# A four-instruction copy on VectorE: a reduce over one element against a plain copy

## The chip, the core and the metric

The kernel runs on one core of one Trainium2 chip. The core has five engines that work side by side and meet through semaphores: TensorE (PE in the profile; its weight loads are PEld), VectorE (DVE), ScalarE (ACT), GpSimd (POOL) and SyncE (SP), which here only issues transfers. The metric is the time of one execution on the device in microseconds (us). The profile rows give times from the start of the program's span.

## The reference

The program computes six sublayers one after the other on x, 64 sequences of 64 rows of 256 numbers, each of the form x = layernorm(x + f(x)). The change lies in the second, a cross-attention. Cut to what matters:

```python
q = rms_norm((x @ wq), q_norm_w)            # 16 heads of 128
k = rms_norm((x @ wk), k_norm_w)            # 4 heads of 128
k_ctx = rms_norm((ctx @ wk_ctx), k_norm_w)
q, k = rope(q), rope(k)
k_full, v_full = concat(k_ctx, k), concat(v_ctx, v)     # each key head serves 4 query heads
scores = einsum(q, k_full) / sqrt(128) + causal_mask
out = einsum(softmax(scores), v_full) @ wo
x = layernorm(x + out)
```

`rms_norm(x, w)` is x * rsqrt(mean(x*x) + eps) * w, one factor for each row and head.

## The kernel before, in words

Each sublayer is one block with a program for each engine. The cross-attention block (`cross_attention_block`, tiles and semaphores named `b_...`) makes 32 turns of 128 rows, that is two sequences of 64 rows. A turn has six projected units (context keys KC, keys K, and four groups of query heads Q to Q+3) and four groups of attention G. The engines' programs are written out by hand: `turn(new, mid, old)` lists on each engine what it does for the newest turn of rows, the one before and the oldest, so that three turns of rows are in work at once. Every engine carries out its list in order, and waits on semaphores inside it. The order of the lists and the semaphores set the order of all work.

The keys are normalised directly. The queries are not: their factor is applied later as the scale of the exponential. What happens to it, in the order of the data:

- VectorE sums the squares (`sum_squares`, L873) into `ss`.
- GpSimd turns the sums into factors `rms` (`rsqrt_q01` and `rsqrt_q23`: a TENSOR_SCALAR at L1087 and a power at L1089). The second of these releases the semaphore `rms_ready[3]`.
- VectorE, in `spread_q` (L908), waits for `rms_ready[3]` and lays the factors out in `q_scale` as the scores need them. The rows of `rms` are (sequence b, row), while the scores of one group put two heads h on the two halves of the partitions. So there are four instructions, one for each pair of h and b: source on the 64 partitions from b*64, destination on the 64 partitions from h*64, 8 numbers for each partition. They have no wait among them.
- VectorE then does `low_o(mid, 3)` (L839) and `maximum(new, 0)`: the row maximum of the first group's scores (L891), and at L896 the shift, minus the maximum times `q_scale`, which reads `mx` and `q_scale`, both in the core's SBUF.
- ScalarE's `exponent` (L1020) uses shift and `q_scale`; four ACTIVATE instructions make a group's probabilities and sums and release `exp_ready[g]`.
- TensorE's `scores(mid, 1)` (L725, L730) waits for `exp_ready[0]`, since all groups of scores share one bank of PSUM.

On GpSimd the power at L1089 is followed, with no further waiting in a steady turn, by `add(new, Q + 1, 0)` and, at the head of the next turn's list, `add(mid, Q + 2, 1)`: two additions of 128x512 numbers at L1079, from SBUF to SBUF. Then comes `add(mid, Q + 3, 0)`, which waits for VectorE's `rope(mid, Q + 3, ...)` (L860 and L865). That is the first item of VectorE's next turn, right behind the shift at L896. TensorE's `turn_unit(mid, Q + 3)` (L714) in turn waits for this third addition.

Of the kernel before, what the change touches and what calls it, by code (L numbers as in the profile page):

```python
# [18 lines left out]
ALU = mybir.AluOpType  # L19
ACT = mybir.ActivationFunctionType  # L20
AX = mybir.AxisListType
# [3 lines left out]
S = 64  # L25
# [483 lines left out]
def cross_attention_block(nc, sh):  # L509
# [14 lines left out]
    KC, K, Q = 0, 1, 2  # L524
    NU = 2 + G
    VC, V = NU, NU + 1
    BANK = (0, 1, 2, 0, 1, 2, 0, 1)
    with ExitStack() as ctx:
        looped = []

        def sb(name, shape, dt=F32):
            return ctx.enter_context(nc.sbuf_tensor("b_" + name, shape, dt))
# [31 lines left out]
        rms = sb("rms", [128, NU, R])  # L564
        q_scale = sb("q_scale", [128, G, 2, 2])
# [56 lines left out]
        def this(i):  # L622
            return nth(i, 1, 1)

        def last(i):
            return nth(i, 1, 0)
# [183 lines left out]
        def _(dve):  # L810
# [89 lines left out]
            def spread_q(i):  # L900

                if i is None:
                    return
                dve.wait_ge(rms_ready[3], this(i))
                dve.wait_ge(exp_ready[G - 1], last(i))
                for h in range(2):
                    for b in range(2):
                        op = dve.tensor_reduce(q_scale[h * S:(h + 1) * S, :, :, b],  # L908
                                               rms[b * S:(b + 1) * S, Q:NU, :].rearrange("p g (a h) -> p g a h", h=2)[:, :, :, h].unsqueeze(3),
                                               AX.X, ALU.max)  # L910
                op.then_inc(q_scale_ready, 1)

            def invert(i, g):
# [9 lines left out]
            def turn(new, mid, old):  # L923
# [25 lines left out]
                sum_squares(new, Q + 2)  # L949
                rope(new, Q + 1, 0, K, False)  # L950
                spread_q(new)
                low_o(mid, 3)
                maximum(new, 0)
# [1844 lines left out]
```

## Time and profile before

| what | value |
|---|---|
| time, median of 3 runs (lowest to highest) | 3075.78 us (3073.8 to 3078.49) |
| time of the profiled execution | 3075.78 us |
| its span | 3073.7 us |
| TensorE busy in the span (weight loads) | 90% (77%) |
| VectorE, ScalarE, GpSimd busy | 62%, 43%, 41% |
| the cross-attention's turns | about 770 to 1700 us |

Busy shares are averages over six sublayers with different limits. A line of "who waited" names the last releaser; a wait costs the kernel time only if the engine that waits is the one that the stage is bound by. Records of GpSimd are rougher than those of the others. The timeline view merges neighbours of one line into one row with a count, and gives the start, the length from the first start to the last end, and in brackets an idle time ahead.

### The profile page before, as it was taken

What the parts mean: (1) busy time and instruction counts of PE and PEld (TensorE: products, weight loads), DVE (VectorE), ACT (ScalarE), POOL (GpSimd) and SP (SyncE); (2) the same over time, 40 slices, a digit from 0 to 9 for tenths busy, and PEclk for the clock granted to TensorE, in tenths of its full rate; (3) what the DMA queues carried; (4) which work ended last, traced back from release to release, by engine and by line L of the source; (5) the groups of instructions that cost most, each with busy time, mean ns of one, the idle gap of its engine ahead of it and who ended that gap; (6) DMA issues with size and microseconds to landing.
All of it is one profiled execution on the core that took longest, in us unless ns stands there. A gap on an engine that the chain in (4) does not pass through costs nothing. (4 is left out here: it accounts for less than half of the span.)

```text
span 3073.7 us, 64555 instructions
## 1 busy us (share of the span) xinstructions
PE 2769.3 (90%) x23444; PEld 2367.3 (77%) x23444; DVE 1909.2 (62%) x4027; ACT 1333.6 (43%) x3154; POOL 1263.3 (41%) x1605
## 2 busy tenths in 40 slices
PE   6999999995999999999999799958999999599994
PEld 6888888884788889888888678846777777377773
DVE  5555555554777777777777344435777676366656
ACT  2222222222666666666666322213333333266656
POOL 3111111112676776776776011113444444234434
PEclk9999999997999999999999899977888888799996
DMA  3000000002000000000000100010000000100001
GB/s 135 7 7 7 3 7 7 7 0 93 6 3 5 4 4 5 3 5 5 3 5 2 42 0 0 0 37 8 12 7 7 10 8 0 38 29 24 24 11 59
DMA packets 42647, 49.10 MB, mean 16 GB/s; under 512 B 4176, under 2 KB 33744, under 8 KB 42064
## 3 DMA queue, kind: packets, MB, share of 16 engines
q1 hardware_dynamic: 42576, 48.16, 4.8%
q8 instruction: 44, 0.72, 0.1%
q14 instruction: 27, 0.22, 0.0%
HBM read 35.57 MB, written 4.19 MB: 13 GB/s over the span
## 5 line engine op out<-in xcount | busy, mean ns | idle before, releaser
L1079 POOL TENSOR_TENSOR b_rows<-b_rows,b_swapped 128x512 f32<-128x512 f32 x160 | 204.4, 1286 | 60.3 <-DVE b_swapped L865 60.3
L1020 ACT ACTIVATE b_probs<-bank,b_shift,b_q_scale 128x128 f32<-128x128 f32 x512 | 228.5, 461 | 0.5
L46 PE MATMUL bank<-a_xT,a_wq 128*128 128x256 f32 x512 | 150.8, 295 | 49.6 <-DVE a_xT L371 49.6
L505 POOL TENSOR_TENSOR a_probs<-a_probs,a_rs 128x512 f32<-128x512 f32 x64 | 66.9, 1045 | 307.0 <-DVE a_rs L404 299.8
L1126 POOL TENSOR_TENSOR b_probs<-b_probs,b_rs 128x512 f32<-128x512 f32 x128 | 133.3, 1042 | 132.9 <-DVE b_rs L917 129.6
L1089 POOL TENSOR_TENSOR b_rms<-b_rms,sh_minus_half 128x8 f32<-128x8 f32 (+1 forms) x128 | 169.8, 1327 | 10.7
L873 DVE TENSOR_REDUCE b_ss<-b_squares 128x4 f32<-128x512 f32 x192 | 125.3, 681 | 73.9 <-ACT b_squares L995 73.9
L124 POOL TENSOR_SCALAR sh_rstd<-sh_meanvar 128x2 f32<-128x2 f32 (+1 forms) x80 | 17.9, 223 | 344.6 <-DVE sh_meanvar L116 265.3
L46 PE MATMUL bank<-b_wo,b_oT 128*128 128x256 f32 x512 | 150.6, 294 | 1.4 <-DVE b_oT L839 1.4
L46 PE MATMUL bank<-a_wo,a_oT 128*128 128x256 f32 x512 | 147.1, 287 | 0.0
L47 PE MATMUL bank<-a_xT,a_wq 128*128 128x256 f32 x512 | 145.5, 284 | 0.0
L48 PE MATMUL bank<-b_wo,b_oT 128*128 128x256 f32 x512 | 145.5, 284 | 0.0
L48 PE MATMUL bank<-a_xT,a_wq 128*128 128x256 f32 x512 | 145.4, 284 | 0.0
L47 PE MATMUL bank<-b_wo,b_oT 128*128 128x256 f32 x512 | 145.4, 284 | 0.0
L47 PE MATMUL bank<-a_wo,a_oT 128*128 128x256 f32 x512 | 143.5, 280 | 0.0
L48 PE MATMUL bank<-a_wo,a_oT 128*128 128x256 f32 x512 | 143.3, 280 | 0.0
L379 DVE TENSOR_TENSOR a_qT<-bank,a_cos 128x256 f32<-128x256 f32 x256 | 95.3, 419 | 72.6 <-PE bank L48 72.6
L2611 ACT COPY d_pT<-bank 128x512 f32<-128x512 f32 x128 | 75.0, 586 | 150.6 <-PE bank L2309 150.1
L46 PEld LDWEIGHTS bank<-a_xT,a_wq 128*128 128x128 f32 x512 | 98.8, 193 | 51.5 <-issue 25.9
L1007 ACT COPY b_qT<-bank 128x512 f32<-128x512 f32 x128 | 75.2, 588 | 140.4 <-PE bank L714 140.4
L1287 DVE TENSOR_TENSOR c_h<-c_silu,bank 128x512 f32<-128x512 f32 x64 | 44.0, 687 | 147.7 <-PE bank L48 146.7
L730 PE MATMUL bank<-b_kT,b_qT 128*128 128x128 f32 x1024 | 135.2, 275 | 0.0
(350 smaller groups left out, 9186.7 us busy)
## 6 DMA issues: line engine op xcount, KB each, us to landing
a_xT_in<-in_xT SPq DMA_DIRECT2D x16, 256.0 KB, 2.7
sh_x<-in_x SPq DMA_DIRECT2D x1, 4096.0 KB, 24.9
b_ctx_in<-in_ctxT SPq DMA_DIRECT2D x32, 128.0 KB, 2.0
d_x_in<-sh_x SPq DMA_DIRECT2D x16, 256.0 KB, 2.3
e_x_in<-sh_x SPq DMA_DIRECT2D x16, 256.0 KB, 2.3
e_cT<-in_ctxT SPq DMA_DIRECT2D x32, 128.0 KB, 2.5
out<-sh_x SPq DMA_DIRECT2D x16, 256.0 KB, 2.1
a_qT<-in_L_attn_Wq SPq DMA_DIRECT2D x1, 2048.0 KB, 8.6
```

Source lines behind the costliest of these rows:

```text
L46: pe.matmul(out, left[0], right[0], start=start, stop=False)
L47: pe.matmul(out, left[0], right[1], start=False, stop=False)
L48: return pe.matmul(out, left[1], right[0], start=False, stop=stop)
L379: last = dve.tensor_tensor(qT[:, g, :, 2 * u + hh, :], bA[u][:, hh * T2:(hh + 1) * T2].rearrange("p (b q) -> p b q", b=NB), cos_b, ALU.mult)
L730: op = pe.matmul(bS[:, o:o + 128], qT[:, g, b, 2 * p:2 * p + 2, :].rearrange("p h q -> p (h q)"), kT[:, g, b].rearrange("p a k -> p (a k)" ...
L873: dve.tensor_reduce(ss[:, unit, :], squares[:, unit % 2, :].rearrange("p (h e) -> p h e", h=R), AX.X, ALU.add).then_inc(summed[unit], 1)
L1007: op = act.copy(qT[:, unit - Q].rearrange("p b h q -> p h b q"), src)
L1020: op = act.activation(probs[:, g % 2, keys], bS[:, keys], ACT.Exp, bias=shift[:, g % 2, a:a + 1], scale=q_scale[:, g, a // 2, a % 2:a % 2 ...
L1079: pool.tensor_tensor(rows[:, unit, :], rows[:, unit, :], swapped[:, half, :], ALU.add).then_inc(added[unit], 1)
L1089: pool.tensor_tensor(ms, ms, sh.minus_half[:, 0:n], ALU.pow).then_inc(rms_ready[step], 1)
L1126: pool.tensor_tensor(pr, pr, rs[:, g % 2, :].unsqueeze(2).to_broadcast([128, R, 128]), ALU.mult).then_inc(probs_ready[g], 1)
L2611: act.copy(pT[:, u % 4, :, :], bP[:, :].rearrange("p (j n) -> p j n", j=4)).then_inc(pT_taken[u], 1)
```

## The change

In `spread_q` the four `tensor_reduce` instructions, each a maximum over a dimension of one element, become four `tensor_copy` instructions with the same source, destination and place in the list. The semaphores stay as they are. No instruction is added, removed or moved on any engine. The values written are the same.

```diff
@@ spread_q, VectorE
                 dve.wait_ge(exp_ready[G - 1], last(i))
                 for h in range(2):
                     for b in range(2):
-                        op = dve.tensor_reduce(q_scale[h * S:(h + 1) * S, :, :, b],
-                                               rms[b * S:(b + 1) * S, Q:NU, :].rearrange("p g (a h) -> p g a h", h=2)[:, :, :, h].unsqueeze(3),
-                                               AX.X, ALU.max)
+                        op = dve.tensor_copy(q_scale[h * S:(h + 1) * S, :, :, b],
+                                             rms[b * S:(b + 1) * S, Q:NU, :].rearrange("p g (a h) -> p g a h", h=2)[:, :, :, h])
                 op.then_inc(q_scale_ready, 1)
```

## Rows read from the trace of the kernel before

**Rows 1.** Windows view of 800 to 1670 us: busy us per engine, TensorE's granted clock.
```profile
core 0: us, PE busy (x) PEld busy (x) DVE busy (x) ACT busy (x) POOL busy (x), PEclk, DMA share, GB/s
800.00:1670.00 870.00, 870.00 (x5689) 776.23 (x5688) 667.91 (x1527) 570.91 (x1646) 618.68 (x717) 1.00 0.02 4
```
**Rows 2.** Waits view, 800 to 1670 us: total us, times, longest us.
```profile
PEld bank L714 <- issue: 11.2, 30, 0.4
PEld bank L725 <- ACT b_qT L1007: 6.4, 30, 0.2
```
**Rows 3.** Timeline of POOL in one turn: start us, length us, instruction.
```profile
1123.11 1.64 POOL L1089 TENSOR_TENSOR b_rms<-b_rms,sh_minus_half 128x8 f32<-128x8 f32 x1
1124.72 2.52 POOL L1079 TENSOR_TENSOR b_rows<-b_rows,b_swapped 128x512 f32<-128x512 f32 x2
1128.97 1.28 POOL L1079 TENSOR_TENSOR b_rows<-b_rows,b_swapped 128x512 f32<-128x512 f32 x1 [1.73 <-DVE b_swapped L865]
```
**Rows 4.** Timeline of DVE in the same turn.
```profile
1124.79 0.67 DVE L908 TENSOR_REDUCE b_q_scale<-b_rms 64x8 f32<-64x8 f32 x4 [0.90 <-POOL b_rms L1089]
1125.49 0.69 DVE L839 TENSOR_TENSOR b_oT<-bank,b_oT 128x512 fp32r<-128x512 f32 x1
1126.10 0.68 DVE L891 TENSOR_REDUCE b_mx<-bank 128x4 f32<-128x512 f32 x1
1126.91 0.35 DVE L896 SCALAR_TENSOR_TENSOR b_shift<-b_mx,b_q_scale 128x4 f32<-128x4 f32 x1
1127.54 0.69 DVE L860 TENSOR_TENSOR b_rows<-bank,b_rope_a 128x512 f32<-128x512 f32 x1 [0.28 <-issue]
...
1131.07 0.69 DVE L891 TENSOR_REDUCE b_mx<-bank 128x4 f32<-128x512 f32 x1 [0.79 <-PE bank L730]
```
**Rows 5.** Timeline of ACT: first and last row of one group's exponential.
```profile
1127.29 0.46 ACT L1020 ACTIVATE b_probs<-bank,b_shift,b_q_scale 128x128 f32<-128x128 f32 x1
...
1128.96 0.20 ACT L1020 ACTIVATION_READ_ACCUMULATOR b_probs<-bank,b_shift,b_q_scale 128x1 f32 x1
```
**Rows 6.** Timeline of PEld: the scores of group 1, then the transposes of Q+3.
```profile
1129.76 0.10 PEld L725 LDWEIGHTS bank<-b_causal,b_ident 128*128 128x128 bf16 x1
...
1130.76 0.46 PEld L714 LDWEIGHTS bank<-sh_ident,b_rows 128*128 128x128 f32 x4
```
**Rows 7.** View of tile b_q_scale: min/median/max ns, first and last start us.
```profile
L908 DVE TENSOR_REDUCE b_q_scale<-b_rms x128: 153/156/161, 770.2 to 1678.2; 64x8 f32<-64x8 f32 x128
L896 DVE SCALAR_TENSOR_TENSOR b_shift<-b_mx,b_q_scale x128: 161/164/916, 771.7 to 1694.4; 128x4 f32<-128x4 f32 x128
```
**Rows 8.** Page, costliest groups: busy us, mean ns of one, idle before.
```profile
L1079 POOL TENSOR_TENSOR b_rows<-b_rows,b_swapped 128x512 f32<-128x512 f32 x160 | 204.4, 1286 | 60.3 <-DVE b_swapped L865 60.3
...
L873 DVE TENSOR_REDUCE b_ss<-b_squares 128x4 f32<-128x512 f32 x192 | 125.3, 681 | 73.9 <-ACT b_squares L995 73.9
```
**Rows 9.** Timeline of DVE in the last sublayer.
```profile
3016.27 0.43 DVE L1494 TENSOR_SCALAR f_fine<-f_scaled 128x512 fp8e4<-128x512 f32 x1
3016.61 0.42 DVE L1495 TENSOR_SCALAR f_over<-f_coarse 128x512 bf16<-128x512 fp8e4 x1
```
**Rows 10.** Timeline of POOL in the same place.
```profile
3016.47 0.59 POOL L1556 TENSOR_SCALAR f_spread<-f_meanvar 128x2 f32<-128x2 f32 x1 [15.44 <-DVE f_meanvar L1531]
```
**Rows 11.** View of line L1556.
```profile
L1556 POOL TENSOR_SCALAR f_spread<-f_meanvar x16: 226/568/594, 3016.5 to 3067.9; 128x2 f32<-128x2 f32 x16
```
**Rows 12.** Timeline of DVE in the fourth sublayer.
```profile
2140.18 0.87 DVE L2454 TENSOR_TENSOR d_qx_whole<-d_qx_centred,d_qx_inv 128x512 int32<-128x512 f32 x1
2141.08 0.98 DVE L2461 TENSOR_TENSOR d_qx_result<-d_qx_whole,d_qx_scale 128x512 f32<-128x512 int32 x1
```
**Rows 13.** Timeline of POOL in the same place.
```profile
2139.23 1.27 POOL L2708 TENSOR_TENSOR d_xb<-sh_x,d_out_bias 128x512 f32<-128x512 f32 x1
2140.44 1.08 POOL L2668 COPY d_qc_spread<-d_qc_bias 128x512 f32<-128x512 f32 x1
```
**Rows 14.** View of line L2668 (POOL).
```profile
L2668 POOL COPY d_qx_spread<-d_qx_bias x16: 611/611/612, 2077.5 to 2578.9; 128x512 f32<-128x512 f32 x16
```
**Rows 15.** View of line L2461 (DVE).
```profile
L2461 DVE TENSOR_TENSOR d_qc_result<-d_qc_whole,d_qc_scale x16: 691/692/693, 2145.8 to 2627.1; 128x512 f32<-128x512 int32 x16
```
**Rows 16.** Lines view of DVE by form: busy us, mean ns, idle before.
```profile
L1533 DVE MEMSET f_edge<- 128x1 f32 x1 | 0.1, 59 | 5.1 <-PEq L2737 5.1
```

## The prediction

> **What bounds the kernel now.** I first asked where the changed line runs. The view of the tile `b_q_scale` [rows 7] shows L908 128 times between 770.2 and 1678.2 us: four instructions in each of 32 turns, all in the cross-attention, and a turn every (1678.2 - 770.2) / 31 = 29.3 us. The windows view of that stage [rows 1] is read next: TensorE is busy for 870 of 870 us at the full granted clock, VectorE for 668, ScalarE for 571, GpSimd for 619. In the waits view [rows 2] TensorE's weight loads wait 0.4 us and 0.2 us a turn, both times downstream of TensorE's own transposes, so these gaps move with it and give nothing back. The stage is therefore bound by TensorE, and a change on VectorE counts by one question: does it make TensorE stand still where it did not?
>
> The timelines of one turn answer where VectorE comes closest to that. GpSimd's power ends at 1123.11 + 1.64 = 1124.75 and frees the four instructions of L908, which start at 1124.79 and end at 1125.46 [rows 3, 4]. Behind them come `low_o`, the row maximum and the shift, which starts at 1126.91 and ends at 1127.26. ScalarE starts its exponential 0.03 us later, at 1127.29, and ends it at 1128.96 + 0.20 = 1129.16 [rows 5]. TensorE takes up the scores that need it at 1129.76 [rows 6]: **slack A is 0.60 us**. On a second path the shift is followed at 1127.54 by the rope of Q+3, that by GpSimd's third addition, 1128.97 to 1130.25, and that by TensorE's transposes at 1130.76 [rows 3, 4, 6]: **slack B is 0.51 us**. A delay of the shift above these slacks is time of the kernel.
>
> **What is removed and added.** Four reduces of 64x8 at 157 ns (their median is 156) go, and four copies of 64x8 come. No such copy is in the trace. The nearest rows are a VectorE instruction that only writes, 59 ns [rows 16], and the small one with two inputs, 164 ns when undisturbed [rows 7]. I take the reduce's own 157 ns, which has the same 8 numbers and partitions. The range these ends allow, -0.10 to +0.01 us for each copy, would be hidden completely if nothing else happened: in the turn read, the shift at L896 does not end by its own length, but when GpSimd's two additions end.
>
> **The cost: who holds the access to SBUF.** GpSimd's two additions run from 1124.72 to 1127.24 [rows 3]. The shift, two inputs from SBUF, lasted 0.35 us instead of 0.164 and ended at 1127.26, 0.02 us behind the second addition [rows 3, 4, 7]. So a VectorE instruction of two SBUF inputs and a GpSimd instruction that reads SBUF exclude each other for a whole instruction. The four reduces, 0.07 us behind the start of the first addition, took their 0.67 us undisturbed all the same: one input each. The question is to which sort a copy belongs. The nearest row is TENSOR_SCALAR, also one SBUF source: 512 numbers took 0.42 to 0.43 us [rows 9] where a reduce over 512 takes 681 ns [rows 8], so it goes through at a faster rate, and while two of them ran, 3016.27 to 3017.03, GpSimd's tiny L1556 stretched from 226 to about 590 ns and ended at 3017.06, when they had ended [rows 9 to 11]. A one-source instruction at the faster rate excludes GpSimd too.
>
> The Trainium skill, in "SBUF — State Buffer", section "Who interferes with whom", says that the pair of ports which VectorE shares with GpSimd is locked for a whole instruction, that copies and TENSOR_SCALAR in their two-port modes take it, and that on this chip `tensor_reduce` never does. The trace agrees on the last two kinds with 226 against 594 ns and with the undisturbed 156 ns; that the copy is of the first sort is shown by no run yet.
>
> I let the copies exclude GpSimd, then, and go through the turn:
>
> - Copy 1 starts as the reduce did, at 1124.79. The first addition has been running since 1124.72 and ends after 1286 ns [rows 8], at 1126.01. That a waiting VectorE instruction then comes before GpSimd's next one is seen in the fourth sublayer: L2708 ended at 2140.50, L2454 had waited since 2140.18, and GpSimd's L2668, due since 2140.44, had to wait for it [rows 12, 13]. Copy 1 ends 0.02 us behind the addition, as the shift did, at 1126.03.
> - Who comes next? GpSimd's second addition is due at 1126.0 and waits. In the fourth sublayer VectorE's L2454 ended at 2141.05 with GpSimd's L2668 waiting since 2140.44, and L2461 started 0.03 us later. GpSimd got in: it ended at 2141.52, L2461 took 0.98 us instead of 0.692, ending after it, and L2668 took 1.08 us instead of 0.611 [rows 12 to 15]. The pair L1494 and L1495 went the other way, GpSimd waited for both, but there the second started at 3016.61, before the first ended at 3016.70 [rows 9, 10]. The four of L908 take 0.67 us together against 4 x 0.157 = 0.63, so they do not overlap: three gaps of about 0.014 us. I take the first pattern: the second addition gets in, and copy 2 waits behind it.
> - The second addition runs to about 1126.03 + 1.25 = 1127.28, copy 2 ends with it, and copies 3 and 4 follow freely at 0.17 us each, since GpSimd's third addition needs the rope behind them. L908 ends at 1127.62 instead of 1125.46: 2.16 us late.
> - Queued behind it on VectorE are `low_o`, the maximum and the shift. Their starts move by 2.16; the shift is now undisturbed, 0.16 instead of 0.35, so its end moves by 2.16 - 0.19 = 1.97 us, to 1129.23. `low_o` late is harmless, its reader, `project_out`, stands behind the third transposes, after 1131.
> - Path A gives a stop of 1.97 - 0.60 = 1.37 us, path B one of 1.97 - 0.51 = 1.46 us. Both are on TensorE's one queue and count once: 1.46. VectorE's next maximum, at 1131.07, waited 0.79 us for TensorE's scores [rows 4] and takes the rest of the delay in, so nothing is carried over into the next turn.
>
> The sum: 32 x 1.46 = 46.7 us, on the profiled execution's 3075.78 us (span 3073.7 and 2.1 around it, and also the median of the runs): **3122 us**. With copies of 59 ns the two free ones save 0.2 us a turn (1.26, so 3116); if some tail of the delay is not taken in, say 0.2 us of the 0.6 that separates 2.16 from 1.46, it is 3129. That is the likeliest case's own range, 3112 to 3131 with a little on either side.
>
> The same skill, in "VectorE: DVE Perf Modes", section "Two Vector instructions with no wait between them", says that an instruction whose input or output starts in another quarter of the partitions than its predecessor's is held until all earlier ones are finished. Here source or destination half changes with every one of the four; by that rule the gaps seen in L908 would be there between the copies too, and the forecast holds rather than the first rival.
>
> **Rivals.**
>
> - *Only the first copy waits.* If the four keep their access once they have it, as L1494 and L1495 did, L908 ends at 1126.03 + 3 x 0.17 = 1126.54, 1.08 us late, and the second addition is pushed to about 1127.8. The shift, at 1127.99, is just free of it; its end is 1.08 - 0.19 = 0.89 late, and TensorE stops for 0.89 - 0.51 = 0.38 us. 32 x 0.38 = 12 us: **3088 us**. For it: rows 9 and 10. Against it: rows 12 and 13, and the gaps in L908.
> - *The copy does not exclude GpSimd at all* (the other side: not slower). If 8 numbers with a stride between them are copied like a reduce, from one side alone, L908 takes 0.24 to 0.67 us from 1124.79 and the shift still ends at 1127.26 with the second addition. The price is 0 for any copy shorter than the reduce, and up to slack B, 0.51 us a turn, for a longer one: **3076 us**. It decides from the point where copy 1 lasts under 0.2 us. For it: no SBUF-to-SBUF copy on VectorE is in the trace. Against it: what TENSOR_SCALAR does. Faster it can hardly be, as the shift's end is set by GpSimd and TensorE has no wait to lose there.
> - *More is lost*: the delay survives the turn and grows to the full 1.97 us each, 32 x 1.97 = 63 us, **3139 us**. Against it is the 0.79 us wait at 1131.07.
>
> In "VectorE: DVE Perf Modes", section "What auto-detection actually checks", the Trainium skill makes the two-port mode depend on one source and a destination in SBUF with even or equal outermost counts. The four groups here are even; by that rule the second rival falls, and no row here shows it for a copy.
>
> **How the numbers follow.** The forecast (two waits a turn, 3122) gets 0.62, only the first copy waiting 0.20, no exclusion 0.13, more lost 0.03, something faster 0.02. The predicted time is that of the first. The range reaches down to take the 3088 of the first rival with some room, 3083, and leaves out the second; upward it ends at 3132. About 0.18 lie outside. A change under 0.2%, 6 us, cannot be told from none. The first rival, 12 us, is over it. Slower: 0.62 + 0.20 + 0.03 = 0.85, less a little for a first rival that falls under the bound: 0.84. Same: 0.14. Faster: 0.02.
>
> **What would show it.** In the changed kernel's timeline the first copy should last about 1.2 us and end 0.02 us after the first addition, the second also about 1.2 us and end with the second addition, the other two about 0.16 us or less. In the view of L896 its steady 348 ns should become about 164. TensorE should wait at L725 or L714 for 1.4 to 1.5 us a turn, on ScalarE's exponential or GpSimd's addition, and nowhere newly else; the turn should be 30.5 us long; the other five sublayers should not move. It is wrong if copy 1 is short (second rival), if copies 2 to 4 are all short (first rival), or if all waits are there and TensorE does not stop, which would mean that the slacks were read wrongly.

## The result, and the profile after

The changed kernel takes 3126.84 us (median of 4 runs, 3124.7 to 3127.12) against 3077.14 us for the kernel before in 4 runs: a ratio of 1.0161, 95% interval 1.0143 to 1.0179. It is slower by 50 us. The forecast was 3122 us, with a range of 3083 to 3132 us. The profiled execution of the changed kernel has a span of 3123.2 us, 49.5 more than before.

The cost lies in the cross-attention. These rows of the changed kernel answer to rows 1 and 2: first the windows view of 800 to 1670 us (busy us of each engine in the stretch), then two rows of the waits view of 800 to 1710 us, a stretch that holds 30 turns (total us, times, longest us). The view's other two waits at these lines, 0.4 us and 0.2 us a turn, are as before:

```profile
800.00:1670.00 870.00, 834.62 (x5387) 735.39 (x5386) 716.42 (x1444) 533.38 (x1547) 586.52 (x678) 1.00 0.01 4
...
PEld bank L725 <- issue: 43.9, 30, 1.5
...
PEld bank L714 <- POOL b_rows L1078: 5.8, 29, 0.2
```

TensorE, busy through all 870 us before, now stands still for 35 us of them, at the full granted clock as before. That is about 1.25 us a turn. Its weight loads wait about 1.46 us a turn ahead of the scores of group 1 (L725) and 0.20 us ahead of the transposes of Q+3 (L714, for GpSimd's third addition). Together that is 1.66 us a turn. The two numbers differ because matmuls already loaded are still recorded as busy while the next weights wait. So the busy time of TensorE shows only part of a stop, and a stop of some tenths of a microsecond can be missing from it; the length of a turn is the safer measure. The length of a turn is read from L825, which VectorE does once a turn (first before, then after; count, min/median/max ns, first and last start in the stretch 850 to 1600 us):

```profile
L825 DVE TENSOR_TENSOR b_ctxT<-b_ctx_in,b_ctxT x26: 424/424/424, 870.1 to 1597.6; 128x256 fp32r<-128x256 f32 x26
```
```profile
L825 DVE TENSOR_TENSOR b_ctxT<-b_ctx_in,b_ctxT x24: 410/411/414, 875.2 to 1582.0; 128x256 fp32r<-128x256 f32 x24
```

(1597.6 - 870.1) / 25 = 29.10 us before and (1582.0 - 875.2) / 23 = 30.73 us after: 1.63 us more. 32 turns of that are 52 us. The profiled executions agree: from the first L908 to the last L896 pass 924.2 us before (770.2 to 1694.4, rows 7) and 976.5 us after (768.7 to 1745.2), 52.3 more, and the rest of the program came out 2.8 us shorter, which leaves the 49.5 us of the span.

The timeline of the changed kernel's VectorE in one turn, to be laid beside rows 4. The four copies are shown one by one, then what follows:

```profile
1143.12 1.24 DVE L908 COPY b_q_scale<-b_rms 64x8 f32<-64x8 f32 x1 [0.90 <-POOL b_rms L1088]
1144.37 1.23 DVE L908 COPY b_q_scale<-b_rms 64x8 f32<-64x8 f32 x1
1145.62 0.17 DVE L908 COPY b_q_scale<-b_rms 64x8 f32<-64x8 f32 x1
1145.80 0.17 DVE L908 COPY b_q_scale<-b_rms 64x8 f32<-64x8 f32 x1
1146.00 0.69 DVE L839 TENSOR_TENSOR b_oT<-bank,b_oT 128x512 fp32r<-128x512 f32 x1
1146.61 0.68 DVE L891 TENSOR_REDUCE b_mx<-bank 128x4 f32<-128x512 f32 x1
1147.42 0.16 DVE L896 SCALAR_TENSOR_TENSOR b_shift<-b_mx,b_q_scale 128x4 f32<-128x4 f32 x1
1148.04 0.69 DVE L860 TENSOR_TENSOR b_rows<-bank,b_rope_a 128x512 f32<-128x512 f32 x1 [0.46 <-issue]
```

GpSimd's two additions in the same turn, to be laid beside rows 3:

```profile
1143.05 1.29 POOL L1078 TENSOR_TENSOR b_rows<-b_rows,b_swapped 128x512 f32<-128x512 f32 x1
1144.29 1.28 POOL L1078 TENSOR_TENSOR b_rows<-b_rows,b_swapped 128x512 f32<-128x512 f32 x1
```

The first addition ends at 1144.34 and copy 1 at 1144.36; the second ends at 1145.57 and copy 2 at 1145.60. Each copy ends 0.02 to 0.03 us behind the addition that ran when it came. The additions lose nothing by it: from the start of the first to the end of the second pass 2.52 us, as in rows 3. Copies 3 and 4 meet nothing and last 0.17 us. The whole of L908 is 2.85 us long instead of 0.67, 2.18 us more.

The rows of ScalarE and of TensorE's weight loads that answer to rows 5 and 6 (each row in its own engine's timeline):

```profile
1147.62 0.46 ACT L1019 ACTIVATE b_probs<-bank,b_shift,b_q_scale 128x128 f32<-128x128 f32 x1 [1.95 <-DVE b_shift L896]
...
1149.28 0.21 ACT L1019 ACTIVATION_READ_ACCUMULATOR b_probs<-bank,b_shift,b_q_scale 128x1 f32 x1
```
```profile
1149.60 0.10 PEld L725 LDWEIGHTS bank<-b_causal,b_ident 128*128 128x128 bf16 x1 [1.45 <-issue]
1149.63 0.97 PEld L730 LDWEIGHTS bank<-b_kT,b_qT 128*128 128x128 f32 x8
1150.80 0.42 PEld L714 LDWEIGHTS bank<-sh_ident,b_rows 128*128 128x128 f32 x4 [0.20 <-POOL b_rows L1078]
```

ScalarE now waits 1.95 us for the shift, and its exponential ends at 1149.49; TensorE's weight loads, idle since 1148.15, go on at 1149.60.

### The profile page after: what moved, and what is told of

The parts are those of the page before. It is cut to its first block and busy times, and to the rows that moved or that the text cites. A ratio compares the mean times of both kernels' runs of the same rounds, so it can differ in the third digit from the quotient of the medians.

```text
span 3123.2 us, 64555 instructions
## 1 busy us (share of the span) xinstructions
PE 2777.4 (89%) x23444; PEld 2366.0 (76%) x23444; DVE 2001.9 (64%) x4027; ACT 1327.3 (42%) x3154; POOL 1262.0 (40%) x1605
## 5 line engine op out<-in xcount | busy, mean ns | idle before, releaser
L46 PE MATMUL bank<-a_xT,a_wq 128*128 128x256 f32 x512 | 150.6, 294 | 49.5 <-DVE a_xT L371 49.5
L756 PE MATMUL bank<-b_pT,b_v 128*128 128x256 f32 x512 | 132.7, 382 | 1.7 <-DVE b_oT L839 1.1
```

What stands on the lines that cost most here:

```text
L46: pe.matmul(out, left[0], right[0], start=start, stop=False)
L756: op = pe.matmul(bO[:, b * 256:(b + 1) * 256], v[:, b, g * HD:(g + 1) * HD], pT[:, g % 2, b].rearrange("p h q -> p (h q)"), start=True, st ...
```

## The experiments

The theory to be tested (A): a one-source VectorE instruction that goes at the faster rate and a GpSimd addition exclude each other, the copies wait for what is left of an addition, and the kernel loses the lateness of what stands behind L908, less a slack. The rivals: B, the disturbed additions are themselves part of the loss; C, the copies are slow by themselves; D, any copy puts the group behind both additions; E, it is peculiar to the copy. All edits are against the kernel before unless another is named. The ratios compare each kernel with runs of the kernel before that were made beside it (median 3076.2 us beside experiments 1 to 4, 3071.47 beside 5 to 8, 3071.54 beside 9 and 10); they differ by up to 0.1% from the quotient of the medians, so nothing is read from a smaller difference. Two lengths are taken from each run: how much later L908 (with what was added to it) ends, relative to its start, than the 0.67 us of before; and the length of a turn from L825 (L826 where the edit adds a line above it).

**1. Thirteen more reduces, no copy.**

```diff
+        pad = sb("pad", [128, 16, G, 2, 2])
...
+                for n, (h, b) in enumerate(([(0, 0), (0, 1), (1, 0), (1, 1)] * 5)[:13]):
+                    op = dve.tensor_reduce(pad[h * S:(h + 1) * S, n, :, :, b], <rms as in L908>, AX.X, ALU.max)
```

> The four reduces of the kernel before stay, and thirteen more reduces of the same 64x8 shape, written to a scratch tile, stand in front of them. No copy is in it. Theory A (the loss of the changed kernel is nothing but the lateness of what stands behind L908): 13 x 0.167 = 2.17 us late, nearly the 2.18 us of the four copies (2.85 instead of 0.67), so the turn should be 30.7 us long and the kernel +50 us against before, about 3127, and TensorE should wait about 1.5 us a turn at the scores of group 1 and 0.2 us at the transposes of Q+3. Rival B (GpSimd's additions being disturbed by the copies is itself a part of the loss): clearly less than +50 us, since the additions are not touched by reduces.

Measured: 3124.4 us, ratio 1.0154 (1.0137 to 1.0171) against its own runs of before, +48 us. VectorE's timeline of this kernel:

```profile
1141.13 2.20 DVE L908 TENSOR_REDUCE b_pad<-b_rms 64x8 f32<-64x8 f32 x13 [0.89 <-POOL b_rms L1094]
1143.26 0.66 DVE L913 TENSOR_REDUCE b_q_scale<-b_rms 64x8 f32<-64x8 f32 x4
1143.94 0.69 DVE L840 TENSOR_TENSOR b_oT<-bank,b_oT 128x512 fp32r<-128x512 f32 x1
```

L908 and L913 together last 2.79 us, 2.12 late, and the turn is 30.67 us long, 1.57 more. No copy meets GpSimd's two additions here, and the loss is the same for the same lateness. Rival B falls: the lateness is all. One detail will be needed below: the first reduce of L913 starts at 1143.26, before L908 has ended at 1143.33. That is the one place in the run of 17 where two neighbours work on the same halves, (0, 0) and again (0, 0); the others are 0.17 us apart.

**2. Only the first is a copy, and 3. four multiplications by 1.0.**

```diff
+                        if h == 0 and b == 0:
+                            op = dve.tensor_copy(...)        # as in the change
+                        else:
                             op = dve.tensor_reduce(...)      # as before
```

> Only the first of the four instructions is a copy, the other three are reduces. Theory A (each copy waits for the GpSimd addition that runs when it starts): the copy takes about 1.24 us, the three reduces about 0.156 us each, L908 ends 1.09 us later than before, the rope starts as much later, less the slack of 0.52 us: 0.55 us a turn, +17 us, about 3094. Rival C (the copies are slow by themselves, 1.24 us for one whose source and destination are the two first halves or whatever stands first): the same duration for this copy; it is told apart by the next kernels. Rival D (any copy puts the whole group at the end of the second addition): +50 us.

```diff
-                        op = dve.tensor_reduce(q_scale[...], rms[...].unsqueeze(3), AX.X, ALU.max)
+                        op = dve.tensor_scalar(q_scale[...], rms[...], 1.0, None, ALU.mult)
```

> The four copies become four multiplications by the constant 1.0 (tensor_scalar, one source), same shape and place. Theory A with the class of instructions (any one-source instruction that goes at the faster rate excludes GpSimd): durations of about 1.24, 1.22, 0.17, 0.17 us, turn 30.7 us, +50 us, about 3127. Rival E (it is peculiar to the copy): four times about 0.16 us and no loss.

Measured: with one copy 3093.21 us, ratio 1.0051 (1.0034 to 1.0067), +17 us; multiplied by 1.0 3126.95 us, 1.0161 (1.0144 to 1.0178), +51 us. The timeline of VectorE with one copy:

```profile
1130.45 1.24 DVE L909 COPY b_q_scale<-b_rms 64x8 f32<-64x8 f32 x1 [0.89 <-POOL b_rms L1093]
1131.71 0.50 DVE L912 TENSOR_REDUCE b_q_scale<-b_rms 64x8 f32<-64x8 f32 x3
```

and the view of the tile in the kernel that multiplies (min/median/max ns):

```profile
L908 DVE TENSOR_SCALAR b_q_scale<-b_rms x128: 165/698/1244, 769.7 to 1730.6; 64x8 f32<-64x8 f32 x128
```

One copy waits for the first addition, and the reduces behind it run through the second undisturbed, so rival D falls: 1.76 us long, 1.09 late, turn 29.65, +0.55. The multiplication behaves as the copy, 165/698/1244 ns where the copy has 166/697/1245, so it is not peculiar to the copy, and rival E falls. Two kinds of instruction are shown to wait, the copy and the multiplication by a constant, and one not to, the reduce; that the faster rate is what they have in common is argued from rows 8 and 9.

**4. Eight copies of half the size.**

```diff
+                        for g in range(0, G, 2):
+                            op = dve.tensor_copy(q_scale[h * S:(h + 1) * S, g:g + 2, :, b], <rms of groups g, g + 1>)
```

> Eight copies of 64x4 in place of four of 64x8: each pair of halves (h, b) is done by two copies one behind the other, groups 0 and 1, then groups 2 and 3. So every second copy starts at the same partitions as the one before it. Theory A1 (GpSimd comes in between any two VectorE instructions when it waits): copy 1 waits for the first addition, copy 2 for the second, six short ones follow; 2.85 + 4 x 0.17 = 3.5 us, 2.85 us late, minus 0.52: +2.3 us a turn, +74 us, about 3151. Theory A2 (two instructions with no change of start partitions run into each other, and GpSimd does not come in between): copy 2 is short, copy 3 waits for the second addition, five short ones follow; about 3.3 us if the pair overlaps, +2.1 us a turn, +67 us. The durations of the eight tell the two apart, not the total.

Measured: 3132.19 us, ratio 1.0177 (1.016 to 1.0194), +56 us. Both totals that were expected are too high, since the pairs overlap more than was reckoned; the durations decide. VectorE's timeline of this kernel, copy 1 alone, copies 1 and 2, copy 3 alone, copies 3 and 4:

```profile
1146.90 1.24 DVE L909 COPY b_q_scale<-b_rms 64x4 f32<-64x4 f32 x1 [0.90 <-POOL b_rms L1089]
1146.90 1.31 DVE L909 COPY b_q_scale<-b_rms 64x4 f32<-64x4 f32 x2 [0.90 <-POOL b_rms L1089]
1148.22 1.15 DVE L909 COPY b_q_scale<-b_rms 64x4 f32<-64x4 f32 x1
1148.22 1.23 DVE L909 COPY b_q_scale<-b_rms 64x4 f32<-64x4 f32 x2
```

Copy 1 waits for the first addition; copy 2 adds only 0.07 us to it, though the second addition is recorded from 1148.07; copy 3, the first on another half, is the one that waits for it. So A2 holds: in this kernel GpSimd comes in between two copies where the second starts on another half of the partitions, and not where it starts on the same one. The small gaps in L908 of before and the overlap of L1494 and L1495 in rows 9, which kept GpSimd out, fit this; they were not tested by themselves. The Trainium skill, "VectorE: DVE Perf Modes", section "Two Vector instructions with no wait between them", has it that an instruction is held until all earlier ones are finished when its input or output starts in another quarter than the last one's. The traces agree: 0.17 us from start to start where a half changes, and in experiments 1 and 4 an overlap where it does not.

**5. The copies with GpSimd idle.** Against the changed kernel:

```diff
                 pool.wait_ge(roped[unit], this(i))
+                if unit == Q + 1:
+                    pool.wait_ge(q_scale_ready, this(i))
```

> The four copies of the changed kernel stay, and GpSimd's addition for Q+1 additionally waits for them (q_scale_ready), so GpSimd is idle while they run. Theory A: all four copies last about 0.165 us, L908 0.67 to 0.70 us. GpSimd's first addition starts about 0.8 us later than before and TensorE, which takes it up with no slack, waits 0.8 us a turn at the transposes of Q+1: +26 us against before, about 3102, so 24 us less than the changed kernel. Rival C (the copies are slow by themselves, the additions only happen to end with them): two copies of 1.2 us again, L908 2.8 us, the additions begin behind it, and the kernel takes 3150 us or more.

Measured: 3104.14 us, ratio 1.0096 (1.0079 to 1.0113) against before. VectorE and GpSimd in the timelines of this kernel, then the waits of its weight loads:

```profile
1134.93 0.71 DVE L908 COPY b_q_scale<-b_rms 64x8 f32<-64x8 f32 x4 [0.90 <-POOL b_rms L1090]
...
1137.09 1.23 DVE L896 SCALAR_TENSOR_TENSOR b_shift<-b_mx,b_q_scale 128x4 f32<-128x4 f32 x1
```
```profile
1135.79 2.52 POOL L1080 TENSOR_TENSOR b_rows<-b_rows,b_swapped 128x512 f32<-128x512 f32 x2 [0.89 <-DVE b_q_scale L908]
```
```profile
PEld bank L714 <- POOL b_rows L1080: 27.1, 29, 0.9
```

The four copies last 0.71 us in all, 164 to 170 ns each. This is the direct proof against rival C: the same copies, and no addition beside them. The loss is now another one, the transposes of Q+1 that wait 0.9 us a turn for the delayed addition (turn 30.01 us), 0.1 more than expected. The shift now meets the delayed additions and lasts 1.23 us, but the waits of TensorE at the scores of group 1 are as before, so this costs nothing. The experiment also shows what the copy itself costs: its median is 168 ns, that of the reduce of the same shape 156 (rows 7), so 12 ns more and not less.

**6. Only the last is a copy.** The edit is that of experiment 2 with h == 1 and b == 1.

> Three reduces, then one copy as the fourth instruction. Theory A (a copy waits for what is left of the addition that runs): it starts 0.51 us behind the first instruction's start, the first addition ends 1.22 us behind it, so the copy lasts 0.73 us, L908 1.24 us, 0.57 us late, just at the slack of 0.52 to 0.55 us: 0 to +2 us, about 3077. Rival C (the copy is slow by itself): 1.24 us for it, L908 1.75 us, 1.08 us late, +17 us as with the first alone.

Measured: 3074.74 us in 10 runs, ratio 1.0007 (0.9997 to 1.0017). Its timeline of VectorE:

```profile
1123.30 0.50 DVE L912 TENSOR_REDUCE b_q_scale<-b_rms 64x8 f32<-64x8 f32 x3 [0.90 <-POOL b_rms L1093]
1123.81 0.73 DVE L909 COPY b_q_scale<-b_rms 64x8 f32<-64x8 f32 x1
1124.57 0.69 DVE L839 TENSOR_TENSOR b_oT<-bank,b_oT 128x512 fp32r<-128x512 f32 x1
1125.18 0.68 DVE L891 TENSOR_REDUCE b_mx<-bank 128x4 f32<-128x512 f32 x1
1125.99 0.16 DVE L896 SCALAR_TENSOR_TENSOR b_shift<-b_mx,b_q_scale 128x4 f32<-128x4 f32 x1
1126.62 0.69 DVE L860 TENSOR_TENSOR b_rows<-bank,b_rope_a 128x512 f32<-128x512 f32 x1 [0.46 <-issue]
```

A copy of the size that took 1.24 us as the first takes 0.73 us as the last: what was left of the addition. L908 is 0.57 us late, and the turn, 29.12 us, is 0.02 us longer. A wait of 0.57 us in every turn costs nothing that these times can tell from none.

**7 and 9. Four and eight more reduces.** The edit of experiment 1 with 4 and 8 for 13.

> Four more reduces in front, no copy: 4 x 0.17 = 0.68 us late. If the cost is lateness less a slack of 0.52 to 0.55 us (the turns measured so far: 2.18 late, 1.63 longer; 1.09 late, 0.55 longer), the turn should be 0.13 to 0.16 us longer, +4 to +5 us, about 3081. If there is no slack and every bit of lateness costs a fixed share (1.63 of 2.18, three quarters), it should be 0.51 us longer, +16 us.

> Eight more reduces in front, no copy: about 1.36 us late. By lateness less a slack of 0.54 us the turn should be 0.82 us longer (29.92 us), +26 us, about 3098. By a share of three quarters it would be 1.02 us, +33 us.

Measured: 3077.99 us in 10 runs, ratio 1.0018 (1.0008 to 1.0027), turn 29.24; and 3098.32 us, ratio 1.0087 (1.007 to 1.0104), turn 29.91. The slack decides, not a share. With four more reduces TensorE's busy time is 870 of 870 us, as before, though the turn is 0.14 us longer: a stop this small does not show there.

**8. The four instructions on ScalarE.**

```diff
@@ ScalarE's turn; spread_q and its call leave VectorE's
                 high_o(old, 3)
+                spread_q(mid)          # waits for rms_ready[3], four act.copy, then q_scale_ready
                 take_turned(mid, Q + 1)
```

> The four instructions are taken from VectorE and done as four copies of ScalarE, at the head of its turn, where it waited 2.3 us for TensorE's transposes. VectorE is relieved by 0.67 us a turn. If TensorE bounds the turn and VectorE's part had slack, the turn stays at 29.10 us and the kernel at 3076, within 0.2%, although the shift ends up to 1.2 us earlier. If the place of L908 in VectorE's list had been on the path that ends last, up to 0.67 us a turn would be won, 21 us.

Measured: 3076.1 us in 10 runs, ratio 1.0013 (1.0003 to 1.0022), so no gain, and 0.1% more that the turn does not show: it is 29.10 us. VectorE's shift of this kernel falls where GpSimd's first addition ends (1124.19) and the second begins, and lasts 0.16 us. Nothing follows from its being early: ScalarE's exponential has TensorE's transposes and its own copy of them, 1124.94 to 1125.53, ahead of it in its list.

```profile
1124.09 0.16 DVE L896 SCALAR_TENSOR_TENSOR b_shift<-b_mx,b_q_scale 128x4 f32<-128x4 f32 x1
```
```profile
1122.97 0.83 ACT L1030 COPY b_q_scale<-b_rms 64x8 f32<-64x8 f32 x4 [0.34 <-POOL b_rms L1086]
1124.94 0.59 ACT L993 COPY b_qT<-bank 128x512 f32<-128x512 f32 x1 [1.13 <-PE bank L714]
1125.55 0.46 ACT L1006 ACTIVATE b_probs<-bank,b_shift,b_q_scale 128x128 f32<-128x128 f32 x1
```

**10. The first two copied.** The edit of experiment 2 with h == 0 alone as the condition.

> The first two instructions are copies, the last two reduces. Theory A (the two waits are the whole loss, and copies that meet no addition cost as much as reduces): durations of about 1.24, 1.23, 0.16, 0.16 us, turn 30.71 us, +50 us, as with four copies, about 3123. If copies 3 and 4 have a share of the loss, clearly less than that.

Measured: 3121.56 us, ratio 1.0166 (1.0149 to 1.0183), turn 30.70. Copies 3 and 4 have no measurable share in the loss.

Side by side, with the turn's lengthening over 29.10 us:

| kernel | L908 ends later by, us | turn longer by, us | difference | time against before |
|---|---|---|---|---|
| last copied | 0.57 | 0.02 | 0.55 | 1.0007 |
| four more reduces | 0.68 | 0.14 | 0.54 | 1.0018 |
| first copied | 1.09 | 0.55 | 0.54 | 1.0051 |
| eight more reduces | 1.36 | 0.81 | 0.55 | 1.0087 |
| thirteen more reduces | 2.12 | 1.57 | 0.55 | 1.0154 |
| first two copied | 2.15 | 1.60 | 0.55 | 1.0166 |
| four multiplications | 2.17 | 1.63 | 0.54 | 1.0161 |
| the change | 2.18 | 1.63 | 0.55 | 1.0161 |
| eight copies | 2.39 | 1.83 | 0.56 | 1.0177 |

Waits and plain extra work lie on one line: lateness less 0.55 us. Experiments 5 and 8 are not in the table, since they change more than the lateness. None of the kernels beats the one before.

## Why the prediction was right, and where a step missed

- **TensorE bounds the stage, and VectorE's part counts only above its slack**: right. Experiment 8 takes 0.67 us a turn from VectorE and wins nothing; experiments 6 and 7 add 0.57 and 0.68 us and cost 0.02 and 0.14.
- **A copy excludes GpSimd's additions**: right, read from TENSOR_SCALAR (rows 9 to 11) before any copy had been seen. Shown by the durations of 1.24, 1.23, 0.17, 0.17 us and by experiments 3, 5 and 6. The second rival, no exclusion, falls. So does the third, a delay that survives the turn: the turn grows by 1.63 us and not by 1.97.
- **Copy 2 waits for the second addition**: right, and experiment 4 shows the condition by which the pattern of rows 12 and 13 was to be chosen over that of rows 9. The first rival, 3088 us, falls; experiment 2 makes one wait by hand and gives 3093.
- **Length of L908**: 2.83 us was worked out, 2.85 measured.
- **Path A**: the shift's end was to move by 1.97 us and TensorE to stop for 1.37 us at the scores; the wait at L725 is 1.45 us, since 0.11 us pass from ScalarE's last row (1149.49) to the weight load, which the slack of 0.60 did not have in it. The shift itself went from 0.35 to 0.16 us, as forecast.
- **Path B, the step that missed**: the sum took 1.97 us for the rope too, on the ground that the undisturbed shift would save 0.19 us. It does not. The rope starts 0.63 us behind the shift's *start* in rows 4 (1126.91, 1127.54) though the shift lasts 0.35 there, and 0.62 behind it in the changed kernel (1147.42, 1148.04), where it lasts 0.16; the gap between the two instructions, marked as issue, grows from 0.28 to 0.46 us. Experiment 6 gives the same 0.63. So the rope is late by the 2.18 us in full, the stop is 2.18 - 0.51 = 1.67 and not 1.46 us (1.66 was measured), and the turn grows by 1.63; the slack that fits all the kernels of the table is 0.55. The term of 46.7 us should have been 52. The kernel's median came out 5 us above the forecast, and 1.4 us of these are the base, 3077.14 us and not 3075.78.
- **What fills the 0.63 us**: the loop of the turns returns between the two instructions, and the rope has three waits. The last turn of the loop is left without a return, and the first is entered without one, with the same two instructions and the same waits. At the exit the rope starts 0.30 us behind the start of the shift, again whether the shift lasts 0.35 us (before, the first two rows) or 0.16 us (after, the other two). The entrance to the loop gives the same 0.30 (806.85 and 807.15 in the kernel before). These are the rows of the exit:

```profile
1679.81 0.35 DVE L896 SCALAR_TENSOR_TENSOR b_shift<-b_mx,b_q_scale 128x4 f32<-128x4 f32 x1
1680.11 0.69 DVE L860 TENSOR_TENSOR b_rows<-bank,b_rope_a 128x512 f32<-128x512 f32 x1
```
```profile
1731.26 0.16 DVE L896 SCALAR_TENSOR_TENSOR b_shift<-b_mx,b_q_scale 128x4 f32<-128x4 f32 x1
1731.56 0.69 DVE L860 TENSOR_TENSOR b_rows<-bank,b_rope_a 128x512 f32<-128x512 f32 x1
```

So about 0.32 us of the interval come with the return. Inside a turn, where a rope with the same three waits follows the shift of group 3, it is 0.13 us from start to start (1114.92 and 1115.05 in the kernel before), so the waits take at most that. What makes the rest of the 0.30 us stays open.

- **VectorE's maximum takes the rest in**: right, and just so. Before, it waited 0.79 us a turn for TensorE (rows 4); in the changed kernel's waits of 800 to 1670 us this entry is gone but for 0.4 us in all. A longer delay carries nothing over either: with eight copies, 0.21 us later still, the entry is the same 0.4 us and the turn grows by 0.20, since TensorE stops for as much longer.
- **Nothing newly late elsewhere**: nearly. TensorE's weight loads wait nowhere else, but the shift of group 3 now meets the addition of K and lasts 1.19 us at 1133.27 instead of 0.16 us (its longest in the view of L896 is 1210 ns). It costs nothing, as the line through the table shows: the thirteen reduces have it too (1.2 us), the last copied has not (its longest shift is 0.64 us), and both lie on it.
- **Two small slips in the working**: 0.7 us and not 0.6 separate 2.16 from 1.46. And a turn of 29.3 us, read from the first and last start of L908, takes in a longer first turn and the last instruction of the last turn; the steady turn is 29.10 us. Neither enters the 3122.

## What to carry to other kernels

Ask of a small VectorE instruction not only how long it is but whether it excludes GpSimd, and what GpSimd has in work at the moment when it is released: here both engines were released by the same event, and four instructions of 0.17 us became 2.85 us. The price of such a wait is the lateness it causes less the slack of the path behind it. Read from one turn's timeline, the two slacks here came out as 0.60 and 0.51 us, and the kernels as a whole showed 0.55: such a reading is good to about a tenth of a microsecond. Count the slack from what really releases the next instruction; an interval marked as issue may start with the start of the instruction before it, and then a shorter predecessor saves nothing.

## What the runs showed that was not expected

A copy of 64x8 from SBUF to SBUF, undisturbed, takes 164 to 170 ns, a little longer than the reduce of the same shape (153 to 161 ns), so that at this size nothing is won by it even with GpSimd idle. Between two waiting queues the access goes back and forth one instruction at a time where VectorE's next one starts on another half of the partitions, and stays with VectorE for a pair that works on the same halves.
